# Attention: the copies of the sampled keys on VectorE moved behind the last helical key block of their head

## The chip, the cores and the metric

The kernel runs on one core of one Trainium2 chip. The metric is the device time of one execution in microseconds, from the first to the last instruction and the little that lies around it. Three runs of the kernel before gave 3896.19, 3896.62 and 3897.67 us; the median is 3896.62 us.

## The reference

The kernel computes one transformer layer on x of 4 x 2048 tokens with 256 features: a layer norm, then attention with 16 heads of width 16 and a mixture of experts on the same normalised input, and the sum of all. The change lies in the attention, whose scores are a mean of an ordinary and of a "helical" term:

```
q = x @ Wq.T + bq; k = x @ Wk.T + bk; v = x @ Wv.T + bv
q_hel = einsum('bshd,hed->bshe', qh, Whel) + bhel        # 64 helical features a head
k_hel = einsum('bshd,hed->bshe', kh, Whel) + bhel
qn = l2norm(q_hel in pairs); kn = l2norm(k_hel in pairs)  # 32 pairs, each scaled to length 1
helical = einsum('bhpsc,bhptc->bhst', scramble(qn), scramble(kn)) / 32
dot = einsum('bshd,bthd->bhst', qh, kh) / sqrt(16)
attn = softmax(0.5 * dot + 0.5 * helical)
out = attn @ v, then @ Wo.T + bo
```

There are 4 x 16 = 64 (batch, head) pairs, called heads below, each with 2048 queries and 2048 keys.

## The kernel before

The program has three parts, one after the other: `tokens` (layer norm, projections, experts), `attention`, and `project` (the output projection). Each engine has an instruction stream of its own, written out by hand, and the streams meet in semaphores; no scheduler moves anything. An engine carries out its stream in the order in which it is written, so a wait holds up everything behind it on that engine.

`attention` goes through the heads two at a time (`pair`, with s = 0 and 1, a loop over the middle pairs). While head n's scores are computed, the inputs of head n+1 are made. On TensorE (PE) a head n has two groups, g = 0 and g = 1, of 16 score steps (`score`, four matmuls of 128x512 each, line 888), and after each group the product of the probabilities with the values (`weigh`, 64 matmuls, line 900). ScalarE (ACT) takes the exponential of each score step (line 827) out of a ring of three PSUM buffers.

Between the score steps stand small matmuls for the coming heads (`helical`, line 920). They make the helical rows of a head, eight blocks per head: blocks 0 to 3 for the queries, blocks 4 to 7 for the keys. Blocks 4 to 7 of head n+1 stand behind the score steps 1, 3, 5 and 7 of group 0 of head n. All go through one PSUM bank, `ps_h`: VectorE (DVE) copies each block out (`take`, line 1008, into `sb_k_own` or `sb_k_mate`), and the matmul of a block waits until the copy of the block before it is done (`hel_out`).

For the softmax a shift is needed that is near the maximum of each row. It is found from a sample of the keys, one in sixteen. The keys of head n+1 come from DRAM into `sb_kb` (`load_rows`, line 738, on SyncE's queue, one of whose copies is `sb_kb<-KS`); when they have landed (`rows_in`), VectorE copies the sampled ones twice, 48x128 elements each, into `sb_k_sample` (`sample`, line 1057) and raises `sample_ready`. TensorE needs them in `maxima` (line 941, eight matmuls), which stands behind score step 15 of group 0 and waits for `sample_ready`. VectorE then takes the maxima (line 1068).

VectorE has much other work for head n+1 between these copies: the query side is scaled to unit length with `square_rough` (line 1029), `ratio` (1033), `newton` (1037) and `unit` (1042), split in a high and a low part (`split`, 1048 and 1050), which SyncE's queue then places in the tiles that the next head's scores read (line 750), and the same for the key side. ScalarE gives the logarithm and the power for it (lines 833 and 838). The outputs of head n-1 are copied out and normalised there too (lines 1102 to 1118).

Of the kernel before, what the change touches and what calls it, by code (L numbers as in the profile page):

```python
# [629 lines left out]
def attention(nc, a, every_key):  # L630

    run = "again_" if every_key else ""
    with ExitStack() as ctx:
# [73 lines left out]
        with nc.Block() as block:  # L707
# [286 lines left out]
            def _(dve):  # L994
# [8 lines left out]
                def take(h, e, bank=ps_h):  # L1003

                    w, chunk, mine = HELICAL[e]
                    dve.wait_ge(hel_ready, h * NHEL + e + 1)
                    dst = (own, mate)[mine][w]
                    dve.tensor_copy(dst[:, :].rearrange("p (q i) -> p q i", q=2)[:, :, chunk * 256:(chunk + 1) * 256],  # L1008
                                    bank.rearrange("p (i q) -> p q i", q=2)).then_inc(hel_out, 1)
# [17 lines left out]
                def square_rough(h, w):  # L1027
                    dve.wait_ge(rough_ready, 2 * h + w + 1)
                    dve.tensor_tensor(work[w][:, :], rough[w][:, :], rough[w][:, :], ALU.mult).then_inc(rough_sq_ready, 1)

                def ratio(h, w):
                    dve.wait_ge(rough_sq_ready, 2 * h + w + 1)
                    dve.tensor_tensor(work[w][:, :], work[w][:, :], mate[w][:, :], ALU.mult).then_inc(ratio_ready, 1)

                def newton(h, w):
                    dve.wait_ge(ratio_ready, 2 * h + w + 1)
                    dve.scalar_tensor_tensor(out=work[w][:, :], in0=work[w][:, :], scalar=-3.0, in1=rough[w][:, :],
                                             op0=ALU.add, op1=ALU.mult).then_inc(inv_ready, 1)

                def unit(h, w):  # L1040
                    dve.wait_ge(inv_ready, 2 * h + w + 1)
                    dve.scalar_tensor_tensor(out=own[w][:, :], in0=own[w][:, :], scalar=-0.0625 if w == Q else -0.5,
                                             in1=work[w][:, :], op0=ALU.mult, op1=ALU.mult).then_inc(unit_ready, 1)

                def split(h, w):
                    dve.wait_ge(unit_ready, 2 * h + w + 1)
                    wait(dve, placed, h * 2 * PLACES)
                    dve.tensor_copy(high[w][:, :], own[w][:, :]).then_inc(high_ready, 1)
                    dve.wait_ge(high_ready, 2 * h + w + 1)
                    dve.tensor_tensor(low[w][:, :], own[w][:, :], high[w][:, :].bitcast(F32), ALU.subtract).then_inc(low_ready, 1)  # L1050

                def sample(h, s, uses):
                    dve.wait_ge(rows_in[s], uses * ROWS_IN)
                    keys = rows_b[K][s][HX:HX + 3 * D, :].rearrange("r (b t) -> r b t", b=TB)[:, :, 0:P // TB]
                    for parity in range(2):
                        r = PAR_ROW * parity
                        last = dve.tensor_copy(k_sample[r:r + 3 * D, parity * P:(parity + 1) * P].rearrange("r (b t) -> r b t", b=TB), keys)
                    last.then_inc(sample_ready, 1)

                def take_maxima(h):  # L1060
                    for part in range(MAX_PARTS):
                        dve.wait_ge(max_ready, h * MAX_PARTS + part + 1)
                        if every_key:
                            at = part // KEY_GROUPS
                            dve.tensor_reduce(row_max[:, part % KEY_GROUPS, at:at + 1], ps_h, AX.X, ALU.max).then_inc(max_taken, 1)
                        else:
                            bank, blk, blks = SAMPLE_PARTS[part]
                            dve.tensor_reduce(row_max[:, 0, :].rearrange("p (q r) -> p r q", q=2)[:, blk:blk + blks, :],  # L1068
                                              bank.rearrange("p (r q t) -> p r q t", q=2, t=P), AX.X, ALU.max).then_inc(max_taken, 1)

                def best_of_maxima(h):
                    dve.wait_ge(max_taken, (h + 1) * MAX_PARTS)
                    dve.tensor_reduce(best[:, :], row_max[:, :, :].rearrange("p g k -> p k g"), AX.X, ALU.max).then_inc(best_ready, 1)

                def split_maxima(h, s, uses):

                    dve.wait_ge(shift_ready, h + 1)
                    if uses is not None:
                        dve.wait_ge(shift_in[1 - s], uses * 32)
                    dve.tensor_scalar(shift_hi[:, :], ps_h[0:TB, 0:P], -1.0, None, ALU.mult).then_inc(shift_hi_ready, 1)  # L1080
                    dve.wait_ge(shift_hi_ready, h + 1)
                    dve.scalar_tensor_tensor(out=shift_lo[:, :], in0=ps_h[0:TB, 0:P], scalar=-1.0, in1=shift_hi[:, :].bitcast(F32),
                                             op0=ALU.mult, op1=ALU.subtract).then_inc(shift_done, 1)

                def copy_v(h, s, loads):
                    dve.wait_ge(v_in[s], loads * 16)
                    dve.tensor_copy(v_ones[:, s, :, 0:D], v_raw[:, s]).then_inc(v_ones_ready, 1)
# [5 lines left out]
                def norm(h, w):  # L1093
                    square_own(h, w)
                    square_mate(h, w)
                    add_squares(h, w)
                    floor_norm(h, w)

                def evacuate(n, s, stores):
                    dve.wait_ge(pv_done, (n + 1) * NG)  # L1100
                    wait(dve, o_stored[s], stores * 16)
                    dve.tensor_copy(o_sb[:, s, :], ps_o).then_inc(o_step, 1)  # L1102

                def measure(n, s):
                    dve.wait_ge(o_step, n * O_STEPS + 1)
                    wait(dve, size_ready, n)
                    dve.scalar_tensor_tensor(out=abs_o[:, :], in0=o_sb[:, s, :], scalar=-1.0, in1=o_sb[:, s, :], op0=ALU.mult,
                                             op1=ALU.max).then_inc(abs_ready, 1)
                    dve.wait_ge(abs_ready, n + 1)
                    dve.tensor_tensor(size[:, :], size[:, :], abs_o[:, :], ALU.add).then_inc(size_ready, 1)  # L1110
# [32 lines left out]
                def pair(i, first, last):  # L1143
                    for s in range(2):
                        n = i * 2 + s
                        more = not (last and s == 1)
                        if not (first and s == 0):
                            evacuate(n - 1, 1 - s, i + s - 1)
                            measure(n - 1, 1 - s)
                        if more:  # L1150
                            copy_v(n + 1, 1 - s, i + 1 + s)
                            take(n + 1, 4)
                            square_rough(n + 1, Q)
                            take(n + 1, 5)
                            if not every_key:
                                sample(n + 1, 1 - s, i + 1 + s)
                            ratio(n + 1, Q)
                            take(n + 1, 6)
                            newton(n + 1, Q)
                            take(n + 1, 7)  # L1160
                            unit(n + 1, Q)
                            split(n + 1, Q)
                            norm(n + 1, K)
                            take_maxima(n + 1)
                            best_of_maxima(n + 1)
                            square_rough(n + 1, K)
                            ratio(n + 1, K)
                            newton(n + 1, K)
                        if not last:
                            take(n + 2, 0)  # L1170
                        if more:
                            unit(n + 1, K)
                        if not last:
                            take(n + 2, 1)
                        if more:
                            split(n + 1, K)
                        if not last:
                            take(n + 2, 2)
                            take(n + 2, 3)
                            norm(n + 2, Q)  # L1180
                        if more:
                            split_maxima(n + 1, 1 - s, i + 1)
                        if not (first and s == 0):
                            normalise(n - 1, 1 - s)
# [158 lines left out]
```

## Time and profile before

| | before |
|---|---|
| median of three runs | 3896.62 us |
| the profiled execution, its own time | 3899.82 us |
| its span | 3897.7 us |
| TensorE busy | 3712.9 us, 95% |
| VectorE busy | 2829.0 us, 73% |
| ScalarE busy | 2589.7 us, 66% |
| DMA, mean | 120 GB/s, queue q1 at 50.9% of 16 engines |
| granted TensorE clock, mean | 0.986 of full speed |

The busy times are sums over the whole span. A timeline row gives the start and the length of an instruction or of a merged run of like instructions; a bracket at its end says how long the engine had been idle before it and which engine or DMA ended the wait. Matmuls overlap in the pipeline, so the start of one lies ahead of the recorded end of the one before it. The attention part lies between about 640 and 3790 us of the span.

### The profile page before, as it was taken

The page shows a single profiled execution, that of the slowest core. Times are in us where ns is not written, and L with a number is a line of the kernel's source. Part 1 is how long each engine was busy: PE and PEld are TensorE (multiplying, and loading weights), DVE is VectorE, ACT ScalarE, POOL GpSimd, SP SyncE. Part 2 cuts the span into 40 slices and gives each one's busy share as a digit, 9 for nine tenths or more (in the row PEclk, how much of TensorE's full clock was granted, in tenths as well). Part 3 has the DMA queues.
Part 4 walks back from the last instruction along what each step waited for, and adds up shares of the span by engine and source line. Part 5 has one row for each costly group of instructions (what it writes and reads, how often), then busy time and mean ns, then how long its engine had stood idle before and what let it go on. Part 6 is the DMA issues. An engine that isn't in the chain of part 4 may idle for free. (4 is left out here: it accounts for less than half of the span.)

```text
span 3897.7 us, 62227 instructions
## 1 busy us (share of the span) xinstructions
PE 3712.9 (95%) x21474; PEld 2648.0 (68%) x21474; DVE 2829.0 (73%) x3875; ACT 2589.7 (66%) x2796; POOL 115.8 (3%) x62
## 2 busy tenths in 40 slices
PE   7999995999999999999999999999999999999977
PEld 6888885666666666666666666666666666666655
DVE  6666666777777777777777777777777777777732
ACT  4454543777777777777777777777777777777750
POOL 1211210000000000000000000000000000000000
PEclk9999997999999999999999999999999999999998
DMA  7655454555555555555555555555555555555427
GB/s 217 197 151 153 153 156 119 106 109 109 109 109 110 109 108 109 109 108 109 109 109 107 108 109 108 108 108 108 108 108 108 108 108 109 107 111 109 97 51 252
DMA packets 291774, 467.32 MB, mean 120 GB/s; under 512 B 66701, under 2 KB 157355, under 8 KB 281323
## 3 DMA queue, kind: packets, MB, share of 16 engines
q1 hardware_dynamic: 283242, 457.85, 50.9%
q10 hardware_dynamic: 8448, 8.39, 0.6%
q8 instruction: 49, 0.80, 0.1%
q14 instruction: 35, 0.28, 0.0%
HBM read 180.63 MB, written 83.10 MB: 68 GB/s over the span
## 5 line engine op out<-in xcount | busy, mean ns | idle before, releaser
L827 ACT ACTIVATE sb_probs<-ps_attention 128x1024 f32<-128x1024 f32 x2048 | 1970.2, 1028 | 794.7 <-PE ps_attention L888 733.6
L888 PE MATMUL ps_attention<-sb_qa,sb_ka 128*128 128x512 f32 x4096 | 1302.0, 399 | 5.4 <-issue 5.4
L888 PE MATMUL ps_attention<-sb_qb,sb_kb 114*128 114x512 f32 x4096 | 1288.5, 395 | 0.0
L888 PEld LDWEIGHTS ps_attention<-sb_qa,sb_ka 128*128 128x128 f32 x4096 | 766.6, 190 | 278.4 <-issue 112.3
L900 PE MATMUL ps_attention<-sb_probs,sb_v_ones 128*32 128x512 f32 x8192 | 916.2, 593 | 0.0
L888 PEld LDWEIGHTS ps_attention<-sb_qb,sb_kb 114*128 114x128 f32 x4096 | 775.8, 189 | 180.5
L900 PEld LDWEIGHTS ps_attention<-sb_probs,sb_v_ones 128*32 128x32 f32 x8192 | 355.0, 110 | 454.4 <-issue 252.9
L1008 DVE COPY sb_q_own<-ps_attention 128x512 f32<-128x512 f32 x128 | 87.9, 687 | 183.2 <-PE ps_attention L920 183.2
L1115 DVE RECIPROCAL sb_o_sum<-sb_o_sum 128x512 f32<-128x512 f32 x64 | 214.6, 3353 | 2.2
L285 ACT ACTIVATE sb_hid<-ps_tokens,sb_b_sb 128x512 f32<-128x512 f32 x144 | 99.2, 689 | 130.4 <-PE ps_tokens L349 107.6
L349 PE MATMUL ps_tokens<-sb_xt_hi,sb_w_hi 128*128 128x512 f32 x416 | 168.1, 404 | 10.8 <-issue 5.7
L349 PE MATMUL ps_tokens<-sb_xt_hi,sb_w_lo 128*128 128x512 f32 x416 | 165.9, 399 | 0.0
L349 PE MATMUL ps_tokens<-sb_xt_lo,sb_w_hi 128*128 128x512 f32 x416 | 165.8, 399 | 0.0
L378 PE MATMUL ps_tokens<-sb_w_hi,sb_hid_lo 128*128 128x256 f32 x576 | 163.1, 283 | 1.7 <-DVE sb_hid_lo L502 1.7
L374 PE MATMUL ps_tokens<-sb_w_hi,sb_hid_hi 128*128 128x256 f32 x576 | 164.3, 285 | 0.0
L375 PE MATMUL ps_tokens<-sb_w_lo,sb_hid_hi 128*128 128x256 f32 x576 | 163.4, 284 | 0.0
L920 PE MATMUL ps_attention<-sb_k_src,sb_hel_w 112*128 112x512 f32 x256 | 108.2, 425 | 57.0 <-DVE sb_k_own L1008 57.0
L1068 DVE TENSOR_REDUCE sb_row_max<-ps_attention 128x4 f32<-128x512 f32 (+1 forms) x192 | 154.4, 860 | 0.0
L1080 DVE TENSOR_SCALAR sb_shift_hi<-ps_attention 16x128 fp32r<-16x128 f32 x64 | 17.8, 279 | 184.3 <-PE ps_attention L949 184.3
L1008 DVE COPY sb_q_mate<-ps_attention 128x512 f32<-128x512 f32 x128 | 88.5, 691 | 84.0 <-PE ps_attention L920 84.0
L1102 DVE COPY sb_o_sb<-ps_attention 128x512 f32<-128x512 f32 x64 | 44.3, 692 | 141.5 <-PE ps_attention L900 141.5
L498 DVE TENSOR_TENSOR sb_hid<-sb_hid,sb_gate_b 128x512 f32<-128x512 f32 x128 | 84.9, 684 | 84.3 <-DMA sb_gate_b<-GS 84.3
(140 smaller groups left out, 4258.4 us busy)
## 6 DMA issues: line engine op xcount, KB each, us to landing
sb_ka<-sb_k_high SPq DMA_DIRECT2D x256, 256.0 KB, 4.4
sb_gate_b<-GS SPq DMA_DIRECT2D x32, 1024.0 KB, 6.7
sb_qa<-sb_q_high SPq DMA_DIRECT2D x128, 256.0 KB, 3.8
sb_qb<-sb_q_high SPq DMA_DIRECT2D x128, 256.0 KB, 4.6
sb_qa<-sb_q_low SPq DMA_DIRECT2D x128, 256.0 KB, 5.3
sb_kb<-sb_k_low SPq DMA_DIRECT2D x128, 256.0 KB, 5.3
sb_q_src<-QS SPq DMA_DIRECT2D x128, 128.0 KB, 5.6
sb_k_src<-KS SPq DMA_DIRECT2D x128, 128.0 KB, 2.6
```

What stands on the lines that cost most here:

```text
L285: act.activation(hid[:, (j * NX + e) % RING, :], ps_a[:, e % 2, :], ACT.Silu, bias=a["b1_sb"][:, e:e + 1]).then_inc(silu_done, 1)
L349: mm = pe.matmul(out, lhs[l](c), rhs[r](c), start=(k == 0), stop=(k == len(terms) - 1))
L374: pe.matmul(out, hid_hi[:, e, s * P:(s + 1) * P], w2_hi[:, e, :], start=False, stop=False)
L375: pe.matmul(out, hid_hi[:, e, s * P:(s + 1) * P], w2_lo[:, e, :], start=False, stop=False)
L378: mm = pe.matmul(out, hid_lo[:, e, s * P:(s + 1) * P], w2_hi[:, e, :], start=False, stop=(e == NX - 1))
L827: act.activation(probs[:, tb % GROUP, half * HALF:(half + 1) * HALF], ps_s[:, BUF[k], :], ACT.Exp, scale=0.125).then_inc(exp_done, 1)
L888: mm = pe.matmul(ps_s[:, BUF[k], c * 512:(c + 1) * 512], rows[K][s][0:depth, tb * P:(tb + 1) * P], rows[Q][s][0:depth, at:at + 512], start ...
L900: mm = pe.matmul(ps_o[32 * c:32 * c + 32, :], v_ones[:, s, V_SLOT[tb], :], probs[:, tb % GROUP, c * 512:(c + 1) * 512], start=(tb == 0), s ...
L920: pe.matmul(ps_h if out is None else out, hel_w[:, mine, :], src[:, chunk * 512:(chunk + 1) * 512], start=True, stop=True).then_inc(hel_re ...
L1008: dve.tensor_copy(dst[:, :].rearrange("p (q i) -> p q i", q=2)[:, :, chunk * 256:(chunk + 1) * 256], bank.rearrange("p (i q) -> p q i", q= ...
L1068: dve.tensor_reduce(row_max[:, 0, :].rearrange("p (q r) -> p r q", q=2)[:, blk:blk + blks, :], bank.rearrange("p (r q t) -> p r q t", q=2, ...
L1115: dve.reciprocal(o_sum[:, :], o_sum[:, :]).then_inc(o_step, 1)
```

## The change

On VectorE, `sample` of head n+1 is called later: it stood between the copies of the helical blocks 5 and 6 and now stands behind the copy of block 7, ahead of `unit` of the queries. Nothing else is changed, and the other four engines' streams are the same.

```diff
                             take(n + 1, 4)
                             square_rough(n + 1, Q)
                             take(n + 1, 5)
-                            if not every_key:
-                                sample(n + 1, 1 - s, i + 1 + s)
                             ratio(n + 1, Q)
                             take(n + 1, 6)
                             newton(n + 1, Q)
                             take(n + 1, 7)
+                            if not every_key:
+                                sample(n + 1, 1 - s, i + 1 + s)
                             unit(n + 1, Q)
                             split(n + 1, Q)
                             norm(n + 1, K)
```

VectorE's stream in the loop over the middle pairs, from the copy of block 5 to `unit`, before (the first row is block 5; `sb_k_own` and the second `sb_k_mate` are blocks 6 and 7):

```order
 L1008 COPY sb_k_mate<-ps_attention 128x2x256
 L1053 REGISTER_ALU
 L1057 COPY sb_k_sample<-sb_kb 48x128 x2
 L1033 TENSOR_TENSOR sb_q_work<-sb_q_work,sb_q_mate 128x1024
 L1006 REGISTER_ALU
 L1008 COPY sb_k_own<-ps_attention 128x2x256
 L1037 SCALAR_TENSOR_TENSOR sb_q_work<-sb_q_work,sb_q_rough 128x1024
 L1006 REGISTER_ALU
 L1008 COPY sb_k_mate<-ps_attention 128x2x256
 L1042 SCALAR_TENSOR_TENSOR sb_q_own<-sb_q_own,sb_q_work 128x1024
```

The same place of VectorE's stream now:

```order
 L1008 COPY sb_k_mate<-ps_attention 128x2x256
 L1033 TENSOR_TENSOR sb_q_work<-sb_q_work,sb_q_mate 128x1024
 L1006 REGISTER_ALU
 L1008 COPY sb_k_own<-ps_attention 128x2x256
 L1037 SCALAR_TENSOR_TENSOR sb_q_work<-sb_q_work,sb_q_rough 128x1024
 L1006 REGISTER_ALU
 L1008 COPY sb_k_mate<-ps_attention 128x2x256
 L1053 REGISTER_ALU
 L1057 COPY sb_k_sample<-sb_kb 48x128 x2
 L1042 SCALAR_TENSOR_TENSOR sb_q_own<-sb_q_own,sb_q_work 128x1024
```

The two copies to `sb_k_sample`, with the address arithmetic of their wait, have moved past `ratio`, the copy of block 6, `newton` and the copy of block 7. The same edit is made in the first and the last pair, which stand outside the loop. The sample of head 0, made ahead of all pairs, stays where it was.

## Rows read from the trace of the kernel before

**Rows 1.** The page: busy time of TensorE, and its granted clock in 40 slices.
```profile
PE 3712.9 (95%) x21474; PEld 2648.0 (68%) x21474; DVE 2829.0 (73%) x3875; ACT 2589.7 (66%) x2796; POOL 115.8 (3%) x62
PEclk9999997999999999999999999999999999999998
```

**Rows 2.** Waits, whole span: waiter <- releaser: us in total, times, longest.
```profile
DVE sb_k_sample L1057 <- DMA sb_kb<-KS: 111.9, 62, 3.1
...
PEld ps_attention L920 <- DVE sb_k_own L1008: 83.6, 61, 2.6
PE ps_attention L920 <- DVE sb_k_own L1008: 57.0, 61, 2.2
```

**Rows 3.** Timeline of TensorE, one head: start, length, instruction, idle before it.
```profile
2040.70 0.40 PE L920 MATMUL ps_attention<-sb_k_src,sb_hel_w 112*128 112x512 f32 x1
...
2046.54 0.63 PE L888 MATMUL ps_attention<-sb_qb,sb_kb 114*128 114x512 f32 x2
2048.25 0.50 PE L920 MATMUL ps_attention<-sb_k_src,sb_hel_w 112*128 112x512 f32 x1 [1.08 <-DVE sb_k_own L1008]
...
2056.05 1.12 PE L941 MATMUL ps_attention<-sb_k_sample,sb_q_src 112*128 112x256 f32 x8
```

**Rows 4.** Timeline of VectorE, the same head and the start of the next group.
```profile
2043.24 0.69 DVE L1008 COPY sb_k_mate<-ps_attention 128x512 f32<-128x512 f32 x1 [0.16 <-PE ps_attention L920]
2045.88 0.46 DVE L1057 CAST sb_k_sample<-sb_kb 48x128 fp32r<-48x128 f32 x2 [1.95 <-DMA sb_kb<-KS]
2046.37 1.23 DVE L1033 TENSOR_TENSOR sb_q_work<-sb_q_work,sb_q_mate 128x1024 f32<-128x1024 f32 x1
2047.51 0.68 DVE L1008 COPY sb_k_own<-ps_attention 128x512 f32<-128x512 f32 x1
...
2049.25 0.68 DVE L1008 COPY sb_k_mate<-ps_attention 128x512 f32<-128x512 f32 x1
2049.85 1.21 DVE L1042 SCALAR_TENSOR_TENSOR sb_q_own<-sb_q_own,sb_q_work 128x1024 f32<-128x1024 f32 x1
...
2066.50 0.69 DVE L1008 COPY sb_q_own<-ps_attention 128x512 f32<-128x512 f32 x1 [2.91 <-PE ps_attention L920]
```

**Rows 5.** Timeline of TensorE, an early head whose keys had landed in time.
```profile
735.22 0.40 PE L920 MATMUL ps_attention<-sb_k_src,sb_hel_w 112*128 112x512 f32 x1
...
739.42 0.40 PE L920 MATMUL ps_attention<-sb_k_src,sb_hel_w 112*128 112x512 f32 x1
...
741.52 0.40 PE L920 MATMUL ps_attention<-sb_k_src,sb_hel_w 112*128 112x512 f32 x1
...
749.22 1.12 PE L941 MATMUL ps_attention<-sb_k_sample,sb_q_src 112*128 112x256 f32 x8
```

**Rows 6.** Timeline of VectorE, that early head.
```profile
737.75 0.69 DVE L1008 COPY sb_k_mate<-ps_attention 128x512 f32<-128x512 f32 x1 [0.27 <-PE ps_attention L920]
738.48 0.46 DVE L1057 CAST sb_k_sample<-sb_kb 48x128 fp32r<-48x128 f32 x2
...
740.11 0.68 DVE L1008 COPY sb_k_own<-ps_attention 128x512 f32<-128x512 f32 x1
...
741.95 0.69 DVE L1008 COPY sb_k_mate<-ps_attention 128x512 f32<-128x512 f32 x1
742.56 1.22 DVE L1042 SCALAR_TENSOR_TENSOR sb_q_own<-sb_q_own,sb_q_work 128x1024 f32<-128x1024 f32 x1
```

**Rows 7.** Timeline of ScalarE, that early head.
```profile
734.48 15.96 ACT L827 ACTIVATE sb_probs<-ps_attention 128x1024 f32<-128x1024 f32 x16 [5.16 <-PE ps_attention L888]
```

**Rows 8.** Timeline of TensorE: the maxima of heads 0, 1 and 63.
```profile
656.34 2.07 PE L941 MATMUL ps_attention<-sb_k_sample,sb_q_src 112*128 112x256 f32 x8 [4.39 <-DVE sb_k_sample L1057]
...
701.96 1.12 PE L941 MATMUL ps_attention<-sb_k_sample,sb_q_src 112*128 112x256 f32 x8
...
3705.71 1.12 PE L941 MATMUL ps_attention<-sb_k_sample,sb_q_src 112*128 112x256 f32 x8
```

**Rows 9.** Timeline of VectorE, the head whose keys landed latest.
```profile
3402.45 0.69 DVE L1008 COPY sb_k_mate<-ps_attention 128x512 f32<-128x512 f32 x1 [0.16 <-PE ps_attention L920]
...
3406.19 0.46 DVE L1057 CAST sb_k_sample<-sb_kb 48x128 fp32r<-48x128 f32 x2 [3.05 <-DMA sb_kb<-KS]
```

## The prediction

> **What bounds the kernel now.** I read the page first. TensorE is busy 95% of the span and its granted clock stands at nine tenths of full speed or more in all 40 slices but two [rows 1]; in the attention, which is most of the span, only time in which TensorE stands still can be won. So the second view is the list of waits, read for TensorE as the waiter. Its largest entry in the attention is line 920, the helical matmul, waiting for VectorE's copy into `sb_k_own`: 57.0 us in 61 waits [rows 2]. The weight loads of the same matmuls give 83.6 us; they run ahead of the matmuls, so this is the same gap seen from earlier and is not added. The same list has VectorE waiting 62 times, 111.9 us, for the DMA `sb_kb<-KS` ahead of the sample copies [rows 2].
>
> Third, the timelines of one head. On TensorE the last score matmuls before the gap are the row at 2046.54, and the helical matmul of block 7 starts only at 2048.25, 1.08 us idle [rows 3]. VectorE shows why: the copy of block 5 ends at 2043.93 (2043.24 + 0.69), then it stands 1.95 us in front of the sample, because the keys have not landed; sample, `ratio` and then the copy of block 6 follow, 2047.51 to 2048.19 [rows 4]. Block 7 has to wait for that copy, since all blocks share one PSUM bank. TensorE restarts 0.06 us after it. The chain is therefore: late keys, VectorE held in order, bank not freed, TensorE idle.
>
> Fourth, the trace holds a head without this. In head 2 the sample starts at 738.48 with no wait behind the copy of block 5 [rows 6], and TensorE puts blocks 6 and 7 at 739.42 and 741.52, 2.10 us apart, with no gap [rows 5]. From block 4 to the maxima TensorE takes 749.22 - 735.22 = 14.00 us there [rows 5], and 2056.05 - 2040.70 = 15.35 us in the stalled head [rows 3].
>
> **The change part by part.**
>
> *What the stall costs.* 15.35 - 14.00 = 1.35 us for a head whose listed idle time is 1.08 us, so each stall costs 0.27 us beyond its entry (the matmul behind it is recorded as 0.50 us instead of 0.40 us, and the pipeline refills). Over all: 57.0 us + 61 x 0.27 us = 57.0 + 16.5 = 73.5 us. A check by another way: from the maxima of head 2 to those of head 63 it is 3705.71 - 749.22 = 2956.49 us for 61 heads, 48.47 us each [rows 5, 8]; from head 1 to head 2, where no stall lies between, it is 749.22 - 701.96 = 47.26 us [rows 5, 8]. 61 x (48.467 - 47.26) = 73.6 us. Both agree on 73.5 us.
>
> *Whether block 7 is then in time.* I lay the new order on the unstalled head's clock, counted from block 4 on TensorE (735.22). The copy of block 5 ends at 3.22 (738.44). `ratio` can start at once and takes 1.23 us [rows 4]: over at 4.45. Block 6 is issued at 4.20 and takes 0.40 us [rows 5], so it is there at 4.60; its copy runs from 4.63 to 5.32. Block 7's matmul is due at 741.52, that is 6.30. About 1.0 us to spare. In head 2 even with the sample in between, the copy of block 6 (740.11 + 0.68 = 740.79, or 5.57) was early enough [rows 6]. The stall goes as a whole in every head.
>
> *Whether the sample waits in its new place.* The copy of block 7 cannot start before that block is computed: 741.95, ending at 742.64, which is 4.20 us behind the end of block 5's copy [rows 6]. In the old place the worst of the 62 waits was 3.05 us behind that end (3403.14 to 3406.19) [rows 9]; the typical one 111.9 / 62 = 1.8 us [rows 2]. The load is issued ahead of all this, from points that keep their place against TensorE, so it lands when it did. It is there at least 1.1 us before the sample asks. The wait of 111.9 us disappears from VectorE as well.
>
> *What the two copies cost where they are now.* 0.46 us, with the start of the next instruction 0.49 us behind theirs (2045.88 to 2046.37) [rows 4]. Behind them is `unit`: 742.56 in head 2 [rows 6], 7.34 on that clock, so 7.83 now. In the stalled head it starts at 2049.85, which is 9.15 behind block 4 [rows 3, 4]; less the 1.35 us by which TensorE itself will be earlier this is 7.80. So against TensorE, `unit` and all that hangs on it (split, SyncE's placing, the key side's norm, ScalarE's logarithm, the row maxima) move by 0.03 us. That is hidden by the 2.91 us in which VectorE waits for TensorE at the next group's first block [rows 4]; if that cover were gone it would cost 61 x 0.03 = 2 us.
>
> *Whether the maxima get their sample in time.* The sample is over at 4.20 + 3.22 + 0.46 = 7.9; TensorE asks for it at 14.00. 6.1 us to spare.
>
> *ScalarE.* With the stall gone it has to give 16 exponentials without a pause. In head 2 it did: 16 in 15.96 us [rows 7], with TensorE at full pace beside it [rows 5]. Nothing.
>
> *Heads 0 to 2.* No stall there, so no gain; the sample of head 0 is not moved, and its 4.39 us wait on TensorE stays [rows 8].
>
> The sum: span 3897.7 - 73.5 = 3824.2 us; with the 2.1 us that lie around the span (3899.82 - 3897.7) 3826.3 us. The profiled execution was 3.2 us above the median of the runs, so the median should be **3823 us**, 1.9% faster.
>
> *A rule weighed against this.* The gap here is the same one in 61 heads, and it stands where one bank, `ps_h`, serves eight blocks. The Trainium skill, Perfetto Trace Analysis, section "Optimization Strategy" under Identifying Performance Opportunities, says that such a consistent bubble on the engine that should be saturated can mean that SBUF or PSUM is too short for the next tile. By that rule a reordering on VectorE would win nothing, since the bank is as single as before, and the time would be that of my first rival.
>
> **The rivals.**
>
> *1. The single bank is the bound, no gain.* TensorE would go on waiting at block 7, 57.0 us in 61 waits, and the time would stay at 3896.6 us. For it: the waits are on that bank's copies. Against it: with the same bank, head 2 has no gap [rows 5]. For the gap to stay, the copy of block 6 would have to end 1.0 us later than worked out above, and nothing stands between it and its block any longer but `ratio`.
>
> *2. ScalarE takes over part of it.* In a stalled head ScalarE catches up during the gap. Without it the ring of three buffers could run full in the second half of group 0 and TensorE would wait for an exponential. If it gave back half, 37 us, the time would be 3860 us. Against it: ScalarE's 16 in 15.96 us in head 2 [rows 7], whose TensorE did not wait.
>
> *3. Slower: the maxima wait for the sample.* `sample_ready` now comes later in VectorE's order. If VectorE reached the sample, or the keys landed, more than 6.1 us later than worked out, TensorE would stand at line 941, as it did once for 4.39 us in head 0 [rows 8]. A delay of 6.1 + 1.2 = 7.3 us is where the stall removed is paid back; one more microsecond per head gives 3896.6 + 61 = 3958 us. Against it: the latest landing of all heads is 1.1 us before the new place, and 7.3 us beyond that is far outside of what 62 landings show [rows 2, 9].
>
> *4. The clock.* A TensorE without gaps could be granted less. The slices of the attention show nine tenths or more with the gaps in 61 heads, and the one that holds head 2, which has none, reads no lower [rows 1]; I give this no time of its own.
>
> **How the numbers follow.** The forecast 0.93; rival 1 0.02; rival 2 0.03; rival 3 and the clock together 0.02. The forecast's own uncertainty: below, nothing more than the counted stalls can go, save errors of their excess (0.27 us read from one pair of heads; at 0.33 it is 4 us more). Above, the 0.03 us per head (2 us), a few stalls that stay at late landings, and some 5 us for small shifts of ScalarE and the queue. That gives 3819 to 3833 us, and with 7 in 100 outside by the rivals and some more for what the terms miss, this is also the range for 8 in 10. A difference of about 0.2%, 8 us, is what a measurement of this kernel can tell from none. Faster by more than that: forecast and rival 2, 0.96; within it: rival 1, 0.02; slower: 0.02.
>
> **What would show it.** In the profile of the changed kernel: TensorE's wait at line 920 for `sb_k_own` gone from 57.0 us to under 2 us; VectorE's wait for `sb_kb<-KS` gone too; TensorE's busy time the same within its excess, the distance from block 4 to the maxima 14.0 us and from head to head 47.3 us throughout; 16 exponentials in one run in group 0; VectorE's wait at the next group's first block still near 2.9 us. Wrong would be: a wait at line 920 of another copy (rival 1), waits of line 888 for `sb_probs` (rival 2), a wait at line 941 for `sb_k_sample` (rival 3), or a granted clock under nine tenths in the middle slices.

## The result, and the profile after

| | before | changed |
|---|---|---|
| median of the runs | 3896.40 us (4 runs) | 3825.76 us (4 runs, 3825.14 to 3826.82) |
| the profiled execution | 3899.82 us | 3825.68 us |
| its span | 3897.7 us | 3823.5 us |
| TensorE busy | 3712.9 us | 3697.0 us |

The changed kernel takes 0.9823 of the time before, 95% interval 0.981 to 0.9835. That is 1.8% faster. The prediction said 3823 us within 3819 to 3833 us.

The list of waits of the changed kernel comes first, in the form of [rows 2]: waiter, releaser, us in total, times, longest.

```profile
DVE sb_q_own L1008 <- PE ps_attention L920: 172.6, 64, 2.8
...
ACT sb_k_rough L833 <- DVE sb_k_mate L1025: 19.3, 63, 0.3
...
DVE sb_k_sample L1057 <- DMA sb_kb<-KS: 1.8, 1, 1.8
```

TensorE has no entry any more for line 920 waiting for VectorE's copy into `sb_k_own`; there were 57.0 us of it in 61 waits [rows 2]. Of VectorE's 111.9 us in front of the sample, one wait of 1.8 us is left, that of head 0, whose sample was not moved.

Next, TensorE in one head of the changed kernel: the blocks 4 and 7 and the maxima, to be read beside [rows 3].

```profile
2013.12 0.40 PE L920 MATMUL ps_attention<-sb_k_src,sb_hel_w 112*128 112x512 f32 x1
...
2019.42 0.40 PE L920 MATMUL ps_attention<-sb_k_src,sb_hel_w 112*128 112x512 f32 x1
...
2027.12 1.12 PE L941 MATMUL ps_attention<-sb_k_sample,sb_q_src 112*128 112x256 f32 x8
```

Block 7 stands 6.30 us behind block 4 and the maxima 14.00 us behind it, with no idle time. These are the distances of head 2 before [rows 5]; the stalled head had 15.35 us [rows 3]. TensorE's busy time fell by 15.9 us as well, close to 61 x 0.27 = 16.5 us: the time that each stall cost beyond its idle entry stood in the records as busy time.

VectorE in the same head, to be read beside [rows 4]:

```profile
2015.65 0.69 DVE L1008 COPY sb_k_mate<-ps_attention 128x512 f32<-128x512 f32 x1 [0.16 <-PE ps_attention L920]
2016.26 1.22 DVE L1033 TENSOR_TENSOR sb_q_work<-sb_q_work,sb_q_mate 128x1024 f32<-128x1024 f32 x1
2017.75 0.69 DVE L1008 COPY sb_k_own<-ps_attention 128x512 f32<-128x512 f32 x1 [0.28 <-PE ps_attention L920]
...
2019.85 0.69 DVE L1008 COPY sb_k_mate<-ps_attention 128x512 f32<-128x512 f32 x1 [0.28 <-PE ps_attention L920]
2020.57 0.46 DVE L1057 CAST sb_k_sample<-sb_kb 48x128 fp32r<-48x128 f32 x2
2021.06 1.23 DVE L1042 SCALAR_TENSOR_TENSOR sb_q_own<-sb_q_own,sb_q_work 128x1024 f32<-128x1024 f32 x1
...
2037.56 0.69 DVE L1008 COPY sb_q_own<-ps_attention 128x512 f32<-128x512 f32 x1 [2.76 <-PE ps_attention L920]
```

The copies of blocks 6 and 7 now wait for TensorE, 0.28 us each, where TensorE waited for the copy of block 6 before. The sample has no wait in its new place. The last row is VectorE's spare time before the next group's first block: 2.76 us where it was 2.91 us [rows 4].

The keys themselves kept their place. In this head they were asked for 1.25 us ahead of block 4, and in that of [rows 3] 1.24 us (the row of the kernel before stands at run 3):

```profile
2011.87 0.83 SPq L738 DMA_DIRECT2D sb_kb<-KS  x2
```

Over the heads 3 to 63 they landed 4.97 us behind block 4 in the median, and 5.02 us in the kernel before.

TensorE's clock did not fall with the gaps gone. The stretch from 700 us to near the end of the attention, first before, then in the changed kernel; the figure of 1.00 is the granted clock:

```profile
700.00:3780.00 3080.00, 3023.02 (x17456) 2043.94 (x17454) 2327.29 (x2750) 2266.42 (x2317) 0.00 (x0) 1.00 0.50 106
700.00:3705.00 3005.00, 3005.00 (x17432) 2051.91 (x17434) 2340.51 (x2752) 2268.61 (x2319) 0.00 (x0) 1.00 0.51 109
```

The first time behind the length is TensorE's busy time: it is now busy in all of the 3005.00 us.

Where the time went along the span is read from the maxima of the heads 0, 2 and 63, beside [rows 5, 8]:

```profile
657.54 2.08 PE L941 MATMUL ps_attention<-sb_k_sample,sb_q_src 112*128 112x256 f32 x8 [4.20 <-DVE sb_k_sample L1057]
...
751.10 1.12 PE L941 MATMUL ps_attention<-sb_k_sample,sb_q_src 112*128 112x256 f32 x8
...
3633.95 1.12 PE L941 MATMUL ps_attention<-sb_k_sample,sb_q_src 112*128 112x256 f32 x8
```

From head 2 to head 63 it is now 3633.95 - 751.10 = 2882.85 us, which is 61 x 47.26 us; before it was 2956.49 us. The difference is 73.6 us. The rest of the span hardly matters, but it is not the same in two executions: up to head 0 the changed kernel took 1.2 us more (657.54 against 656.34), from head 0 to head 2 0.7 us more, and from head 63 to the end 189.5 instead of 192.0 us.

### The profile page after: what moved, and what is told of

Same layout as the page of the kernel before. It is cut to its first block and busy times, and to the rows that moved or that the text cites. A ratio compares the mean times of both kernels' runs of the same rounds, so it can differ in the third digit from the quotient of the medians.

```text
span 3823.5 us, 62227 instructions
## 1 busy us (share of the span) xinstructions
PE 3697.0 (97%) x21474; PEld 2656.8 (69%) x21474; DVE 2840.5 (74%) x3875; ACT 2590.3 (68%) x2796; POOL 115.7 (3%) x62
## 5 line engine op out<-in xcount | busy, mean ns | idle before, releaser
L1008 DVE COPY sb_q_own<-ps_attention 128x512 f32<-128x512 f32 x128 | 88.0, 687 | 172.6 <-PE ps_attention L920 172.6
L920 PE MATMUL ps_attention<-sb_q_src,sb_hel_w 112*128 112x512 f32 x256 | 103.6, 407 | 25.3 <-DMA sb_q_src<-QS 12.6
```

The source lines that it names most:

```text
L920: pe.matmul(ps_h if out is None else out, hel_w[:, mine, :], src[:, chunk * 512:(chunk + 1) * 512], start=True, stop=True).then_inc(hel_re ...
```

## The experiments

Times are medians. The kernel before ran beside each group of runs, at 3897.45 us (runs 1 to 4), 3896.16 us (5 to 8) and 3897.64 us (9 to 11). Single runs of one kernel differ by up to 13 us (before: 3891.96 to 3905.38 us in 13 runs). So the arguments go by distances inside the traces wherever possible; the quantity used most is the time from the maxima of head 2 to those of head 63.

### 1. The sample behind block 6

```diff
                             take(n + 1, 6)
+                            if not every_key:
+                                sample(n + 1, 1 - s, i + 1 + s)
                             newton(n + 1, Q)
                             take(n + 1, 7)
```

(Against the kernel before, whose call behind `take(n + 1, 5)` is gone; so in runs 2, 4 and 11.)

> The sample stands behind the copy of helical block 6, ahead of newton and of the copy of block 7. Theory (the stall is VectorE's wait for the keys standing ahead of the copy of block 6, on which TensorE's block 7 waits): VectorE waits for the keys again, about 0.5 to 1 us a head, but nothing on TensorE asks for the copy behind it before the maxima, so TensorE does not stand still: 3826 us, like the changed kernel, and no wait at line 920 for sb_k_own. Rival (the sample has to stand behind the last block of its head, because its wait holds up whatever copy comes next): part of the stall stays, 0.5 us a head or more, 3856 us or above.

Measured: 3825.42 us, ratio 0.9812 (0.9794 to 0.9829), and 2882.85 us from head 2 to 63, the same as the changed kernel to 0.01 us. The time was right, but not the wait: I had expected VectorE to stand 0.5 to 1 us a head, and its list of waits has

```profile
DVE sb_k_sample L1057 <- DMA sb_kb<-KS: 3.1, 4, 2.2
```

in four heads only, head 0 among them. The copy of block 6 itself ends so late, 5.3 us behind block 4, that the keys have landed by then in nearly all heads. What follows: the sample has to leave the place ahead of block 6's copy, and need not go behind the last block.

### 2. The sample behind ratio

```diff
                             ratio(n + 1, Q)
+                            if not every_key:
+                                sample(n + 1, 1 - s, i + 1 + s)
                             take(n + 1, 6)
```

> The sample stands behind ratio, still ahead of the copy of block 6. Theory: ratio (start to start 1.14 us) now runs inside the wait for the keys, so each stall is shorter by 1.14 us. Of the 61 stalls of the kernel before, 29 were later than that, by 5.4 us in all; with the restart cost of up to 0.27 us for each of them 9 to 13 us stay: 3835 to 3839 us. Rival (what counts is the place against the last block, not the length of the work between): the stall stays as a whole and the time is near 3896 us.

Measured: 3833.86 us, ratio 0.9838 (0.9821 to 0.9855), 1 us below what was expected. The waits:

```profile
DVE sb_k_sample L1057 <- DMA sb_kb<-KS: 41.1, 59, 1.7
...
PEld ps_attention L920 <- DVE sb_k_own L1008: 14.0, 39, 0.9
...
PE ps_attention L920 <- DVE sb_k_own L1008: 1.2, 4, 0.5
```

VectorE's wait falls from 111.9 to 41.1 us, by 1.14 us a head, the time from the start of `ratio` to the start of what follows it. TensorE's matmuls show only 1.2 us idle in 4 heads, but from head 2 to 63 it is 2890.47 us, 7.6 us more than without any stall. The remainder is in heads where block 7 came late by less than the matmuls in flight had still to run; it is seen in the weight loads (39 waits) and in the distances, and not in TensorE's idle time. The gain is thus a matter of how much work lies ahead of the wait.

### 3. The keys asked for earlier, VectorE's order as before

```diff
                             load_rows(n + 1, 1 - s)
+                        if not first:
+                            store_o(n - 2, s)
...
                             load_shift(n + 1, 1 - s)
-                        if not (first and s == 0):
-                            store_o(n - 1, 1 - s)
...
+                store_o(NH - 2, 0)
                 store_o(NH - 1, 1)
```

> VectorE's order is that of the kernel before. On SyncE's queue the store of a head's output goes behind the loading of the next keys instead of ahead of it, so the keys are asked for when the shift rows have been sent, some 4.7 us earlier (about 2033.9 instead of 2038.6 in the head shown). Theory: they land before the copy of block 5 is over, VectorE's wait for sb_kb goes, and with it TensorE's wait at line 920: 3826 us. Rival (the order on VectorE or the single bank makes the stall, whatever the landing): near 3896 us; a smaller gain would say that loads that start earlier collide with the placing of the key tiles.

Measured: 3825.51 us, ratio 0.9809 (0.9792 to 0.9826), 2882.86 us from head 2 to 63. In its timelines, SyncE's queue, TensorE's block 4 and VectorE's sample of one head (its lines 921 and 1058 are 920 and 1057 of the kernel before, as in runs 5, 6, 9 and 10):

```profile
2052.89 0.83 SPq L738 DMA_DIRECT2D sb_kb<-KS  x2
...
2055.40 0.37 SPq L762 DMA_DIRECT2D OS<-sb_o_sb  x1
...
2058.48 0.40 PE L921 MATMUL ps_attention<-sb_k_src,sb_hel_w 112*128 112x512 f32 x1
...
2061.74 0.46 DVE L1058 CAST sb_k_sample<-sb_kb 48x128 fp32r<-48x128 f32 x2
```

The same load on SyncE's queue in the kernel before, for the head of [rows 3]:

```profile
2039.46 0.83 SPq L738 DMA_DIRECT2D sb_kb<-KS  x2
```

The keys are asked for 5.6 us ahead of block 4, where it was 1.2 us (2039.46 against 2040.70), and the sample starts 3.26 us behind it without a wait, in its old place. The stall is gone with VectorE's order untouched, and with the single bank untouched. Together with the change, which left the landing where it was, this run settles the cause: the stall needed both, keys that land late and a wait for them ahead of the copy of block 6. Taking away either one removes all of it.

### 4. The sample behind the norm of the keys

```diff
                             norm(n + 1, K)
+                            if not every_key:
+                                sample(n + 1, 1 - s, i + 1 + s)
                             take_maxima(n + 1)
```

> The sample stands behind the norm of the keys, right ahead of the row maxima. Theory: it is over some 14.8 us behind block 4, while TensorE asks for it at 14.0 us, so TensorE stands at line 941 for about 0.8 us a head, with the restart up to 1.1 us: 62 heads, 50 to 67 us, 3876 to 3893 us, and the wait shows at line 941 for sb_k_sample. Rival (the maxima and the exponentials are slack here, since VectorE waits 2.9 us later in the head): no loss, 3826 us.

Measured: 3926.24 us, ratio 1.0071 (1.005 to 1.0092). Slower than before, by the mechanism expected but 100 us above the changed kernel where 50 to 67 us were expected. TensorE's block 4 and maxima, then VectorE's last steps, in one head:

```profile
2054.51 0.40 PE L920 MATMUL ps_attention<-sb_k_src,sb_hel_w 112*128 112x512 f32 x1
...
2070.03 1.21 PE L941 MATMUL ps_attention<-sb_k_sample,sb_q_src 112*128 112x256 f32 x8 [1.35 <-DVE sb_k_sample L1057]
...
2068.71 0.69 DVE L1025 TENSOR_SCALAR sb_k_mate<-sb_k_mate 128x1024 f32<-128x1024 f32 x1
2069.43 0.46 DVE L1057 CAST sb_k_sample<-sb_kb 48x128 fp32r<-48x128 f32 x2
2070.57 2.42 DVE L1068 TENSOR_REDUCE sb_row_max<-ps_attention 128x4 f32<-128x512 f32 x3 [0.67 <-PE ps_attention L941]
```

The maxima come 15.52 us behind block 4 instead of 14.00. The error in my expectation: I took the norm's end in head 2 (14.80 us behind block 4) and subtracted 0.49 us, because the sample was no longer ahead of it. But the copy of block 7 waits for its block in either case, so nothing behind it moves up; the norm ends at 14.89 us here. The sample then ends at 15.38, 1.38 us late, and with the restart that is 1.52 us. From head 2 to 63 it is 2982.15 us, 99.3 us above 2882.85, or 1.63 us a head. The 0.11 us between 1.52 and 1.63 us lie behind the start of the maxima: from there to the next head's block 4 it is 33.37 us here and 33.26 us in the changed kernel.

### 5 and 6. The sample made twice, in the old and in the new place

```diff
+                    for parity in range(2):
+                        r = PAR_ROW * parity
+                        dve.tensor_copy(k_sample[r:r + 3 * D, parity * P:(parity + 1) * P].rearrange("r (b t) -> r b t", b=TB), keys).then_inc(copied, 1)
+                    dve.wait_ge(copied, 2 * h + 2)
                     for parity in range(2):
```

> The kernel before with the sample made twice in its place (four copies instead of two, the same bytes written again). Theory: everything behind the keys' landing is on TensorE's path, so two more copies, 0.46 to 0.49 us a head, come out in full: 61 x 0.49 = 30 us, 3926 us, and TensorE's wait at line 920 for sb_k_own grows from 57 to about 86 us. Rival (only the landing counts, VectorE has slack): 3897 us.

> The changed kernel with the sample made twice in its new place. Theory: the copies are off the path there, with 6.1 us to the maxima and 2.8 us to the next group's first block: 3826 us. Rival (what hangs on unit, ScalarE's logarithm and the placing, has no slack): up to 62 x 0.49 = 30 us more, 3856 us.

Measured in the new place: 3827.54 us, ratio 0.9819 (0.9802 to 0.9837), and 2882.86 us from head 2 to 63, no change at all. The copies come out of VectorE's spare time; this wait was 172.6 us in the changed kernel:

```profile
DVE sb_q_own L1009 <- PE ps_attention L921: 140.4, 64, 2.3
```

32.2 us less in 64 waits, 0.50 us each, is just the added pair of copies.

Measured in the old place: 3941.23 us where 3926 us were expected, ratio 1.0116 (1.0098 to 1.0133), the profiled execution 3932.27 us. TensorE's wait came as expected, 86 us:

```profile
PE ps_attention L921 <- DVE sb_k_own L1009: 86.8, 61, 1.8
```

But from head 2 to 63 the trace has 2992.53 us, 109.7 us above 2882.85, and 86.8 + 61 x 0.27 explains only 103.3 of it. Head for head, the time from block 4 to the maxima less 14.00 us exceeds the listed idle time by 0.3 us in 57 heads and by 1.8 us in four. In one of these, TensorE's restart reads:

```profile
839.09 0.50 PE L921 MATMUL ps_attention<-sb_k_src,sb_hel_w 112*128 112x512 f32 x1 [1.68 <-DVE sb_k_own L1009]
839.43 0.95 PE L889 MATMUL ps_attention<-sb_qa,sb_ka 128*128 128x512 f32 x2
840.18 1.05 PE L889 MATMUL ps_attention<-sb_qb,sb_kb 114*128 114x512 f32 x2
...
843.31 0.63 PE L889 MATMUL ps_attention<-sb_qb,sb_kb 114*128 114x512 f32 x2
```

A pair of matmuls takes 1.05 us here and 0.63 us again from 843.31 on. The stretches ahead of the stall with its 1.68 us, behind it, and later, with the granted clock in the column behind POOL's:

```profile
825.00:839.00 14.00, 12.41 (x74) 8.29 (x64) 10.06 (x16) 7.89 (x9) 0.00 (x0) 1.00 0.60 113
839.40:842.80 3.40, 3.40 (x10) 2.59 (x9) 3.24 (x5) 1.02 (x1) 0.00 (x0) 0.52 0.47 131
843.00:849.00 6.00, 6.00 (x29) 4.95 (x29) 5.28 (x6) 6.00 (x7) 0.00 (x0) 1.00 0.85 186
```

The clock is 1.00, 0.52, 1.00: after the stall TensorE runs at the lower of its two levels, 1.2 GHz, for 3.4 us. This accounts for the profiled execution. The other three took 3940 to 3943 us, 8 to 11 us more, and have no trace; run 9 asks why. The two runs together say that a microsecond of VectorE's work costs nothing behind the copy of block 7 and all of itself ahead of block 6, and in a few heads more than itself.

### 7 and 8. The kernel before again, and both remedies together

Run 7 is the kernel before, unchanged. Run 8 is the changed kernel with the edit of run 3.

> The kernel before once more, for a second profile. The measured gain is 70.6 us between the medians, and 74.2 us between the two spans. Theory: the stall depends on when the keys land and so varies from one execution to the next; the profiled execution of before, 3.2 us above the median, had some 3 us more of it. Then time and stall go together: an execution of 3896.4 us should show about 54 to 55 us at line 920 for sb_k_own in place of 57.0. Rival (the difference lies in the start or the end of the program): 57 us again at a lower time.

> The changed kernel with the keys also asked for earlier, as in the run with the store behind the loads. Theory: TensorE no longer waits for the sample in any head, so an earlier landing buys nothing: 3826 us within 1.5 us. Rival (the two remedies add up, each removes a part): several us faster.

Run 7: 3898.9 us, ratio 1.0004 (0.9994 to 1.0014), its profiled execution 3901.65 us:

```profile
PE ps_attention L920 <- DVE sb_k_own L1008: 58.7, 61, 1.8
```

1.7 us more idle than in the first profile, at 1.8 us more time. The direction is that of the theory, the lower time that I asked about did not occur, and a pair of executions proves little, as run 9 shows.

Run 8: 3825.34 us, ratio 0.9812 (0.9794 to 0.983), 2882.85 us from head 2 to 63. The two remedies do not add; each removes all of it. So no version here beats the changed kernel by more than the runs differ.

### 9 and 10. The sample twice again, and three times

Run 9 repeats run 5. Run 10 adds a third pair of copies in the old place, in the same way as the second.

> The kernel before with the sample made twice, once more, for a second profile and more times. In the first one the profiled execution took 3932 us and the others 3940 to 3943 us. In its trace 57 of 61 heads lose what the longer stall explains; four lose 1.8 us more, and in these the matmuls behind the stall run for 3.4 us at a granted clock of 0.52. Theory: a stall of this length can cost TensorE its clock, in some heads and not in others, and the slower executions had more such heads: each 8 to 11 us above the profiled one would be 4 to 6 more of them, so a profiled execution near 3941 us should show 8 to 10 heads with the low clock. Rival: the difference lies in later keys or in the other parts of the program; then the number of such heads stays near 4 at any time.

> The kernel before with the sample made three times in its place. Plain theory: two more pairs of copies, 2 x 0.49 us a head, come out in full and nothing else: the stall is 2.4 us a head on average, 3826 + 61 x 2.2 = 3960 us. Theory of the clock: the longer stall costs the clock in many heads, each 1.8 us more; if in all of them 110 us more, 4070 us; in between, 3960 us + 1.8 us x the number of heads whose matmuls behind the stall run at the lower clock in the trace.

Run 9: 3937.35 us (3937.96 profiled), ratio 1.0104 (1.0084 to 1.0124). Five heads with the lower clock, not 8 to 10, 5.7 us slower than the profiled execution of run 5:

```profile
PE ps_attention L921 <- DVE sb_k_own L1009: 87.4, 61, 1.9
```

The way from head 2 to 63 is 2994.55 us, only 2.0 us longer than in run 5; 3.3 us of the difference are ahead of head 0 (658.1 against 654.8 us). My theory for the slower executions of run 5 is thus not borne out: more of this difference lies ahead of the attention than in it. Why the other executions of run 5 took 3940 us and more stays open.

Run 10: 4042.08 us (4039.04 profiled), ratio 1.0373 (1.0352 to 1.0394):

```profile
PE ps_attention L921 <- DVE sb_k_own L1009: 119.8, 63, 2.6
```

Here the excess over the idle time is 0.3 us in 11 heads and 1.7 to 1.8 us in 50. From head 2 to 63 212.9 us are lost: 119.4 us of idle time in these 61 heads, 61 x 0.27 = 16.5 us of restart, and 50 x 1.54 = 77 us of lower clock. Less these 77 us the times are 3965 us (median) and 3962 us (profiled), near the 3960 us that I named as the plain theory. The heads with the lower clock had stalls from 1.65 us up, but some heads with stalls up to 2.08 us kept the full clock, and so did the one of 2.2 us in the kernel before [rows 2].

### 11. The sample behind the split of the queries

```diff
                             split(n + 1, Q)
+                            if not every_key:
+                                sample(n + 1, 1 - s, i + 1 + s)
                             norm(n + 1, K)
```

> The sample stands behind the split of the queries, ahead of the norm of the keys. By the order of head 2 of the kernel before, the split is over 10.5 us behind block 4 and the sample 10.9 us, while TensorE asks for it at 14.0 us: no stall, 3826 us. It also tells whether the loss behind the norm (3926 us, where the sample ended 15.4 us behind block 4) is one of place against TensorE's 14.0 us. Rival (any place behind unit costs, since the placing or ScalarE's logarithm of the keys is late): 3850 us or more.

Measured: 3824.68 us, ratio 0.9817 (0.98 to 0.9833), 2882.85 us from head 2 to 63. So from behind block 6 to behind the split any place is as good as any other. Only the place behind the norm, which ends after 14.0 us, is too late.

## Why the prediction was right

**The bound.** Late keys, VectorE held in order, bank not freed, TensorE idle: the first two links were changed one at a time. Earlier keys (run 3), and the sample behind the held copy (the change, runs 1 and 11) each remove the stall as a whole; work taken out of the held stretch (run 2) shortens it and work put in (run 5) lengthens it by its own length. The third link, that block 7 waits because all blocks share one bank, is read from the program and from the waits; no run gave block 7 another bank.

**The size.** 73.5 us were summed from 57.0 us of idle time and 0.27 us of restart in each of 61 stalls. The way from head 2 to 63 became 73.6 us shorter. The span was to be 3824.2 us and is 3823.5 us. That the two agree to 0.7 us is in part luck, since the parts of the span outside the heads 2 to 63 vary by more than that from one execution to the next.

**The step that missed: from the span to the median.** I subtracted 3.2 us, the amount by which the profiled execution of before lay above its median. The profiled execution of the changed kernel lay at its median (3825.68 against 3825.76), so the median is 2.8 us above the 3823 us. Since the attention between heads 2 and 63 repeats to 0.01 us in six kernels without the stall (the changed one and runs 1, 3, 6, 8 and 11), the scatter of these lies ahead of it and behind it: the maxima of head 0 started between 655.8 and 664.7 us in them. Why the profiled execution of before was 3.2 us high is not settled: its stalls or the other parts.

**Block 7 in time.** Its matmul was to start 6.30 us behind block 4, the copy of block 6 to run from 4.63 to 5.32; the rows give 6.30, 4.63 and 5.32.

**The keys landed.** At least 1.1 us was to be in hand. No wait is left; and run 1, where the sample asks 2.1 us earlier than in the change, found the keys late in only three heads, by 0.20 to 0.35 us (the 2.2 us of its list are head 0, which was not moved).

**VectorE behind the sample: right in kind, short in size.** `unit` was to start at 7.83 us and to be 0.03 us later against TensorE than before. It starts at 2021.06 - 2013.12 = 7.94, which is 0.14 us later than the 7.80 us of the stalled head. The term that was too small: the sample does not overlap the end of the copy in front of it as `unit` did (it starts at 2020.57, 0.03 us behind that copy's end, where `unit` started 0.08 us ahead of it [rows 6]). It is paid out of the 2.91 us, of which 2.76 us are left, and ScalarE's wait for the norm of the keys grows from 2.8 us in 18 waits to 19.3 us in 63, at no cost.

**The rivals.** The single bank alone is not the bound: blocks 4 to 7 go through it at 2.10 us without a wait in the changed kernel. The Trainium skill (Perfetto Trace Analysis, "Optimization Strategy" under Identifying Performance Opportunities) says that a consistent bubble can mean too little SBUF or PSUM. Here 61 bubbles went with no buffer added, so what the prediction drew from that rule for its first rival, that a reordering wins nothing, does not hold. Whether a second bank would have removed them too, no run shows. ScalarE took over nothing; it gives 16 exponentials in one run of 15.96 us as in [rows 7]. A sample that is late for the maxima does cost time, as run 4 shows, only not in the place that the change uses. The clock stayed at 1.00 from 700 to 3705 us of the span with TensorE busy all the time; where it fell within the heads, in runs 5, 9 and 10, it fell behind long stalls.

## What to carry to other kernels

When the engine at the bound waits for a cheap copy, look at what stands in front of that copy on its own engine: here it was a wait for a DMA, for work that nobody needed until 9 us later. Put a waiting instruction behind those that others wait for, and check its own deadline; both edges can be read from one head of the trace that happened to be undisturbed. What is taken off in front of an instruction that waits for something else anyway moves nothing behind it.

## What the runs showed of the hardware

A short stall of TensorE can cost more than its length. With stalls of 1.65 us and more, some were followed by 3.4 us at a granted clock of about 0.52, in which the matmuls lost 1.54 us: 4 and 5 of 61 heads at a mean stall of 1.4 us, 50 of 61 at a mean of 2.0 us. With the stalls of the kernel before, mean 0.93 us and one of 2.18 us among them, none of its 61 heads was; nor was any in run 4, whose stalls in front of the maxima were 1.18 to 1.36 us in 61 heads. Which of the stalls is hit was not settled.

TensorE's idle entries are not all of a stall: each had 0.27 us beyond the listed idle time, and in run 2 lateness of up to 0.42 us showed in no idle entry of the matmuls at all, only in the distances (7.6 us in all in run 2, with 1.2 us listed).
